# Context attentions of a twelve-part network: values and sums in one product, first scores among the key products

**Profile.** How to read it: one execution, slowest core, us unless ns; L and a number is a source line. 1 busy time by engine, 2 the same in 40 slices (tenths; PEclk the granted TensorE clock), 3 DMA queues, 4 the chain that set the end, 5 groups by cost and what they waited for, 6 DMA issues and landing times.

```text
span 1024.9 us, 25759 instructions
## 1 busy us (share of the span) xinstructions
PE 842.5 (82%) x11422; PEld 511.8 (50%) x11422; DVE 571.7 (56%) x896; ACT 349.0 (34%) x565; POOL 200.0 (20%) x247
## 2 busy tenths in 40 slices
PE   5776889999889997686772378998999765799998
PEld 3635854445756664343341245675666345344443
DVE  2466339853465557638748863456555654706442
ACT  3223136542523332434331132243333241353431
POOL 2107006651134431000004000014443140000000
PEclk8567569999999997788665578999999875799999
DMA  6020020551300000500440004230000210013000
GB/s 219 3 78 3 3 65 1 188 165 39 106 1 3 3 3 4 184 2 1 166 164 2 2 1 167 68 99 2 2 2 2 95 74 2 22 36 110 21 0 20
DMA packets 22592, 54.46 MB, mean 53 GB/s; under 512 B 4145, under 2 KB 6970, under 8 KB 22226
## 3 DMA queue, kind: packets, MB, share of 16 engines
q1 hardware_dynamic: 22482, 52.82, 15.5%
HBM read 52.19 MB, written 0.62 MB: 52 GB/s over the span
## 4 chain that ended last, share of the span: by engine, by line
PE 66%; DVE 19%; issue 4%; DVEq 3%; ACT 3%; DMA 2%; SPq 1%; POOL 1%; POOLq 0%
PE ps L2341 6%; PE ps L2324 6%; PE ps L1310 5%; PE ps L1277 5%; PE ps L561 5%; PE ps L1225 3%; PE ps L1014 3%; PE ps L993 3%; PE ps L999 3%; PE ps L357 3%; PE ps L403 2%; PE ps L1186 2%; PE ps L1190 2%; PE ps L311 2%; DVE RX L1231 2%
## 5 line engine op out<-in xcount | busy, mean ns | idle before, releaser
L1296 ACT ACTIVATE PTXB<-ps 128x1024 f32<-128x1024 f32 x64 | 65.5, 1024 | 125.3 <-PE ps L1288 63.1
L1231 DVE TENSOR_REDUCE RX<-ps 128x4 f32<-128x1028 f32 x64 | 78.6, 1229 | 46.2 <-PE ps L1225 46.2
L419 POOL TENSOR_TENSOR SHARED<-SCRATCH,CST 128x512 f32<-128x512 f32 x32 | 42.0, 1348 | 191.5 <-DVEq L1979 145.8
L1277 PE MATMUL ps<-SHARED 64*128 64x256 f32 x512 | 72.6, 402 | 2.0 <-ACT PTXB L1296 2.0
L2377 ACT ACTIVATE SHARED<-ps,BIAS 128x512 f32<-128x512 f32 x72 | 49.1, 687 | 61.5 <-PE ps L2341 51.6
L1131 POOL TENSOR_TENSOR SHARED<-SCRATCH 128x512 f32<-128x512 f32 x36 | 50.1, 1410 | 86.3 <-ACT SCRATCH L1049 86.3
L1336 POOL TENSOR_TENSOR SHARED<-SCRATCH,CST 128x1024 f32<-128x1024 f32 x16 | 31.8, 1996 | 172.7 <-DVE SCRATCH L2238 130.2
L2324 PE MATMUL ps<-XN,TURNS 128*128 128x512 f32 x128 | 60.7, 603 | 0.0
L2341 PE MATMUL ps<-SHARED,TURNS 128*128 128x512 f32 x128 | 59.6, 593 | 0.5 <-ACT SHARED L2377 0.5
L1277 PEld LDWEIGHTS ps<-SHARED 64*128 64x128 f32 x512 | 44.7, 186 | 24.2 <-issue 21.5
L369 ACT ACTIVATE SCRATCH<-SCRATCH 128x512 f32<-128x512 f32 x28 | 17.6, 629 | 93.7 <-DVE SCRATCH L379 93.7
(11 more groups left out here) (448 smaller groups left out, 1661.3 us busy)
## 6 DMA issues: line engine op xcount, KB each, us to landing
PTXB<-in_ctx SPq DMA_DIRECT2D x32, 257.0 KB, 2.7
TURNS<-in_l2f_w SPq DMA_DIRECT2D x16, 512.0 KB, 6.7
TURNS<-in_ctx SPq DMA_DIRECT2D x8, 514.0 KB, 4.3
TURNS<-in_ctx_tok SPq DMA_DIRECT2D x8, 512.0 KB, 6.0
TURNS<-in_l3f_w SPq DMA_DIRECT2D x1, 3584.0 KB, 12.6
TURNS<-in_l0f_w SPq DMA_DIRECT2D x2, 1536.0 KB, 7.9
PX<-combine_rows SPq DMA_DIRECT2D x6, 512.0 KB, 4.0
TOK<-combine_rows SPq DMA_DIRECT2D x6, 512.0 KB, 4.9
```

Source lines behind the costliest of these rows:

```text
L419: pool.tensor_tensor(out[:, 4 * t:4 * t + 4, :].rearrange("p b (h q) -> p b h q", h=4), over(tile4(src, t), 2, 4), over(cst("in_four").rea ...
L1231: dve.tensor_reduce(NEGMAX[:, 4 * b:4 * b + 4], ps[:, 0:4, 0:KEYS], AX.X, ALU.max, negate=True).then_inc(sem(n + "_mx"), 1)
L1277: pe.matmul(ps[:, 4 + r, c * 2 * P:(c + 1) * 2 * P], KALL[64 * r:64 * r + 64, b, c * P:(c + 1) * P], QB[64 * r:64 * r + 64, b % 16, :], st ...
L1296: act.activation(PTX[:, b % 2], ps[:, 4:6, :], ACT.Exp).then_inc(sem(n + "_ex"), 1)
```

**Starting point.**

| | us |
|---|---|
| median of three runs | 1024.61 |
| the profiled execution, its own time | 1026.68 |
| span of the profile | 1024.9 |
| TensorE, VectorE, ScalarE, GpSimd busy | 842.5, 571.7, 349.0, 200.0 |
| TensorE busy between 301 and 371 us (loop of the first attention) | 68.82 of 70 |
| TensorE busy between 707 and 777 us (loop of the second) | 69.44 of 70 |
| granted clock of TensorE in both stretches | 1.00 |

**Reference program.**

```python
def _L1_xattn_ref(Q, K, V, mask, wq, bq, wk, bk, wv, bv, wo, bo, wnq, bnq, wnk, bnk, temperature, gamma):
    ...
    q = _split_heads(Q @ wq + bq)
    k = _split_heads(K @ wk + bk)
    v = _split_heads(V @ wv + bv)
    qf = jnp.tanh(q @ wnq + bnq)
    kf = jnp.tanh(k @ wnk + bnk)
    scores = jnp.einsum('bhqd,bhkd->bhqk', qf, kf) / jnp.sqrt(jnp.float32(D_K))
    scores = scores / temperature
    scores = jnp.where(mask == 0, jnp.float32(-1000000000.0), scores)
    attn = jax.nn.softmax(scores, axis=-1)
    ctx = jnp.einsum('bhqk,bhkd->bhqd', attn, v)
    out = ctx.transpose(0, 2, 1, 3).reshape(B, S, D_MODEL) @ wo + bo
    rms = jax.lax.rsqrt(jnp.mean(out * out, axis=-1, keepdims=True) + EPS)
    return out * rms * gamma
...
x = x + _L1_xattn_ref(_layernorm(x, axis=-1), ctx_1024, ctx_1024, mask_1x1xSxS2_ik1, ...)
...
x = x + _L2_attn_ref(_layernorm(x, axis=-1), ...)
...
x = x + _L3_xattn_ref(_layernorm(x, axis=-1), ctx_1024, ctx_1024, ...)   # the same attention: no tanh, no mask, no rms
```

**Change tried.** Values and sums. The values of a batch are stored with two columns of ones amid each 16, so that a weight block of 32 columns holds four heads' share of values and a column of ones; each matmul then streams 64 columns of the exponential instead of 128, and the second product with ones is gone. The number of matmuls stays. The result takes 256 columns of one bank (7) where it took 512 of two. VectorE masks it with two patterns (fours), and one matmul with sum_row brings the sums to their heads' rows.

Order. Six of the key products stand in the layer norm and 26 after the query product, and the first six scores stand among them. The turned maxima lie in bank 6 rather than in the scores' bank 0. The last key's scores come in two halves (iterations 14 and 27). Sums, division and output product go in five pieces, the first over half of the batches, the last over two batches with its fold on VectorE.

The differential attention projects and rotates the keys before the queries, with one product of the keys' rotation on GpSimd and the scale in ScalarE's copy.

```diff
+        "fours": np.where(c2 < P, p % 32 // HD == c2 // 32, p % 32 == SUM_ROW[c2 % P // 32]),
+        "sum_row": (p // 32 == c // 32) & (p % 32 == SUM_ROW[c % 32 // HD]),
...
+            if b == 0:
+                dve.memset(VALL[:, :, :, 16:18], 1.0)
+            two = ps[:, 6 + b % 2, 0:2 * P].rearrange("p (x u d) -> p x u d", x=8, u=2)
+            dve.tensor_copy(VALL[:, b, :, 0:16], two[:, :, 0])
+            dve.tensor_copy(VALL[:, b, :, 18:34], two[:, :, 1]).then_inc(sem(n + "_vev"), 1)
...
-            if b >= 5 and b % 4 == 1:
-                pe.wait_ge(sem(n + "_ng"), since(n + "_ng", (b - 1) // 4))
+            if b == 5:
+                pe.wait_ge(sem(n + "_ng"), since(n + "_ng", 1))
...
+        def turn_at(k):
+            return ps[:, 0, 3 * P:4 * P] if k == 0 else ps[:, 6, 0:P]
         def turn_tensor(pe, n, k):
             pe.wait_ge(sem(n + "_pt"), since(n + "_pt", k + 1))
-            pe.wait_ge(sem(n + "_mx"), since(n + "_mx", min(4 * k + 5, B)))
-            pe.matmul(ps[:, 0, 3 * P:4 * P], MAXP[:, k % 2, :], IDB[:], start=True, stop=True).then_inc(sem(n + "_tu"), 1)
+            if k == 0:
+                pe.wait_ge(sem(n + "_mx"), since(n + "_mx", 5))
+            if k == 1:
+                pe.wait_ge(sem(n + "_vev"), since(n + "_vev", B))
+            if k == 4:
+                pe.wait_ge(sem(n + "_el"), since(n + "_el", 1))
+            if k == 5:
+                pe.wait_ge(sem(n + "_dr"), since(n + "_dr", 1))
+            pe.matmul(turn_at(k), MAXP[:, k % 2, :], IDB[:], start=True, stop=True).then_inc(sem(n + "_tu"), 1)
...
-            bank = 6 + m % 2
             pe.wait_ge(sem(n + "_ex"), since(n + "_ex", b + 1))
             if b == 0:
                 pe.wait_ge(sem(n + "_vev"), since(n + "_vev", B))
-            if b % 2 == 0 and m >= 2:
-                pe.wait_ge(sem(n + "_fx"), since(n + "_fx", m - 1))
-            for x in range(2):
-                for c in range(2):
-                    for g in range(4):
-                        lhs = VALL[:, b, c * P + 32 * g:c * P + 32 * g + 32] if x == 0 else cst("ones")[:, 0:32]
-                        i = pe.matmul(ps[32 * g:32 * g + 32, bank, 2 * x * P + s:2 * x * P + s + P], lhs,
-                                      PTX[:, b % 2, g // 2, c * 2 * P + g % 2 * P:c * 2 * P + g % 2 * P + P],
-                                      start=(s == 0 and x == 0 and c == 0), stop=(c == 1), skip_group_check=True)
+            if b % 2 == 0 and m >= 1:
+                pe.wait_ge(sem(n + "_fx"), since(n + "_fx", m))
+            for c in range(2):
+                for u in range(2):
+                    for t in range(4):
+                        at = c * 2 * P + t % 2 * P + 64 * u
+                        i = pe.matmul(ps[32 * t:32 * t + 32, 7, s + 64 * u:s + 64 * u + 64], VALL[:, b, 4 * c + t, 2 * u:2 * u + 32],
+                                      PTX[:, b % 2, t // 2, at:at + 64],
+                                      start=(s == 0 and c == 0 and u == 0), stop=(c == 1), skip_group_check=True)
             i.then_inc(sem(n + "_od"), 1)
...
-            dve.tensor_tensor(OUTS[:, m % 2, :].rearrange("p (x c) -> p x c", x=4),
-                              ps[:, 6 + m % 2, :].rearrange("p (x c) -> p x c", x=4),
-                              over(cst("in_four"), 1, 4), ALU.mult).then_inc(sem(n + "_fx"), 1)
+            dve.tensor_tensor(OUTS[:, m % 2, :].rearrange("p (x s c) -> p x s c", x=2, s=2),
+                              over(ps[:, 7, 0:2 * P].rearrange("p (s c) -> p s c", s=2), 1, 2),
+                              over(cst("fours").rearrange("p (x c) -> p x c", x=2), 2, 2), ALU.mult).then_inc(sem(n + "_fx"), 1)
...
+            bank = 0 if h else 6
             pe.wait_ge(sem(n + "_pr"), since(n + "_pr", 1))
-            pe.wait_ge(sem(n + "_nt"), since(n + "_nt", 1))
-            pe.wait_ge(sem(n + "_ng"), since(n + "_ng", 8))
-            pe.matmul(ps[:, h, :], cst("same_head"), half(A0, h), start=True, stop=False, skip_group_check=True)
+            pe.wait_ge(sem(n + "_nt"), since(n + "_nt", h + 1))
...
-        PIECES = ((0, 8), (8, 16), (16, 24), (24, 28), (28, B))
-        def finish_vector(dve, n, x):
-            c = slice(PIECES[x][0] * Q, PIECES[x][1] * Q)
-            h = PIECES[x][0] // 16
-            dve.wait_ge(sem(n + "_el"), since(n + "_el", h + 1))
-            dve.wait_ge(sem(n + "_yo"), since(n + "_yo", PIECES[x][1] // 2))
-            dve.tensor_tensor(A4[:, c], A4[:, c], A5[:, c], ALU.add)
-            dve.wait_ge(sem(n + "_tl"), since(n + "_tl", h + 1))
-            dve.tensor_tensor(A3[:, c], A3[:, c], A1[:, c], ALU.add)
-            dve.drain()
+        PIECES = ((0, 16, 6, 2, 0), (16, 24, 1, 3, 0), (24, 28, 1, 3, 256), (28, 30, 1, 3, 384), (30, B, 0, 6, 0))
+        def piece(x):
+            return slice(PIECES[x][0] * Q, PIECES[x][1] * Q)
+        def projected(x):
+            a, b, _, bank, at = PIECES[x]
+            return ps[:, bank, at:at + (b - a) * Q]
+        def sums_tensor(pe, n, x):
+            a, b, bank = PIECES[x][0:3]
+            if x == 1:
+                pe.wait_ge(sem(n + "_mx"), since(n + "_mx", B))
+            if x in (2, 3):
+                pe.wait_ge(sem(n + "_dr"), since(n + "_dr", x))
+            if x == 4:
+                pe.wait_ge(sem(n + "_el"), since(n + "_el", 2))
+            pe.wait_ge(sem(n + "_yo"), since(n + "_yo", b // 2))
+            pe.matmul(ps[:, bank, 0:(b - a) * Q], cst("sum_row"), A4[:, a * Q:b * Q],
+                      start=True, stop=True).then_inc(sem(n + "_dn"), 1)
+        def sums_vector(dve, n, x):
+            a, b, bank = PIECES[x][0:3]
+            dve.wait_ge(sem(n + "_el"), since(n + "_el", b // 17 + 1))
+            dve.wait_ge(sem(n + "_dn"), since(n + "_dn", x + 1))
+            dve.tensor_tensor(A4[:, piece(x)], ps[:, bank, 0:(b - a) * Q], A5[:, piece(x)], ALU.add).then_inc(sem(n + "_dr"), 1)
+            dve.drain()
+        def share_gpsimd(pool, n, x):
+            pool.drain()
+            pool.tensor_tensor(A3[:, piece(x)], A3[:, piece(x)], A1[:, piece(x)], ALU.add).then_inc(sem(n + "_pf"), 1)
+        def share_vector(dve, n, x):
+            dve.wait_ge(sem(n + "_tl"), since(n + "_tl", 2))
+            dve.tensor_tensor(A3[:, piece(x)], A3[:, piece(x)], A1[:, piece(x)], ALU.add)
+            dve.drain()
+        def divide_vector(dve, n, x, a, b):
+            c = slice(a * Q, b * Q)
             dve.reciprocal(A4[:, c], A4[:, c])
             dve.drain()
-            dve.tensor_tensor(A2[:, c], A3[:, c], A4[:, c], ALU.mult).then_inc(sem(n + "_att"), 1)
-        SEGMENTS = ((0, 12), (12, 24), (24, B))
-        EARLY_SCORES = {25: 0, 26: 1, 27: 2, 28: 3, 29: 4}
-        def ctx_tensor(pe, n, wk, wv, masked):
+            if x < 4:
+                dve.wait_ge(sem(n + "_pf"), since(n + "_pf", x + 1))
+            m = dve.tensor_tensor(A2[:, c], A3[:, c], A4[:, c], ALU.mult)
+            if b == PIECES[x][1]:
+                m.then_inc(sem(n + "_att"), 1)
+        def fold_vector(dve, n):
+            m = B // 2 - 1
+            c = slice(2 * m * Q, B * Q)
+            four = OUTS[:, m % 2, :].rearrange("p (x h c) -> p x h c", x=4, h=4)
+            two = SUMS[:, m % 2, :].rearrange("p (x h c) -> p x h c", x=4, h=2)
+            dve.drain()
+            dve.tensor_tensor(two, four[:, :, 0:2], four[:, :, 2:4], ALU.add)
+            dve.drain()
+            dve.tensor_tensor(SCRATCH[:, 3:5, c].rearrange("p x (b q) -> p x b q", b=2),
+                              two[:, :, 0].rearrange("p (x b) q -> p x b q", x=2),
+                              two[:, :, 1].rearrange("p (x b) q -> p x b q", x=2), ALU.add).then_inc(sem(n + "_yo"), 1)
+            dve.drain()
+        def out_tensor(pe, n, wo, x):
+            pe.wait_ge(sem(n + "_att"), since(n + "_att", x + 1))
+            pe.matmul(projected(x), wo, A2[:, piece(x)], start=True, stop=True).then_inc(sem(n + "_ou"), 1)
+        SEGMENTS = ((0, 3), (3, 6), (6, B))
+        EARLY_SCORES = {11: 0, 14: 1, 17: 2, 20: 3, 24: 4, 30: 5}
+        FIRST_TURN = 28
+        def ctx_tensor(pe, n, wk, wv, wo, masked):
             pe.wait_ge(sem(n + "_q0"), since(n + "_q0", 2))
             for b in range(*SEGMENTS[2]):
                 kv_tensor(pe, n, wk, wv, b)
                 if b in EARLY_SCORES:
                     scores_tensor(pe, n, masked, EARLY_SCORES[b])
-            turn_tensor(pe, n, 0)
-            scores_tensor(pe, n, masked, 5)
+                if b == FIRST_TURN:
+                    turn_tensor(pe, n, 0)
             for i in range(B + 1):
                 if i < B:
                     turned_tensor(pe, n, masked, i)
...
                     values_tensor(pe, n, i - 1)
                 if i + LAG < B:
                     scores_tensor(pe, n, masked, i + LAG)
-                if i in (27, 28):
-                    last_scores_tensor(pe, n, masked, i - 27)
+                if i in (14, 27):
+                    last_scores_tensor(pe, n, masked, i // 27)
```

(152 more changed lines are left out.)

43 lines of the change are left out of this document (12 added, 31 removed), and 4 rows, old and new, of the table FAMILIES.

**Outcome.** The edit saved 3.8% of the run time.

The changed kernel takes 986.18 us, the median of four runs (980.43 to 991.17), against 1023.77 us before: ratio 0.962, 95% interval [0.958, 0.967], 37.6 us less. The prediction was 981, between 966 and 999.

A forecast was written before the change was run, and what follows sets the result against it. TensorE was taken to set the pace in the attentions' steady loops. Savings of 26 (loop), 12 (ahead), 7 (end) and 5 us (differential attention) sum to 50, discounted to 44: 981 us predicted, between 966 and 999.

The forecast's parts named there:

- the one named first: Attention loops: value products with sums from a spare row stream 64 columns instead of 128, 1.01 us taken as 0.5.
- The loop's pace: Steady loop of each context attention: period from 3.04 to about 2.55 us, 0.5 us in 26 batches, 26 us in all.
- the round through the exponential: Attention loop: TensorE needs the 1.02 us exponential's end before its next 1.38 us; scores and values (1.15) just cover it.
- the sum: Predicted savings of loop, stretch ahead, end and differential attention together: 50 us, discounted to 44.
- The last six batches: End of each attention's loop: batches without scores, held by ScalarE, save little.
- the sums' own product: End of each attention: the sums' own products cost 1.5 us each, taken off the gain there.
- Ahead of the loop: Before each attention's first exponential: six key and value products there, the other 18 later; 6 us less each, 12 in all.
- The end: End of each attention: halves, earlier divisions, smaller last piece save perhaps 5 us, less 1.5 for sums; 7 in all.
- The differential attention: Differential attention: keys first lets the spread that feeds the first scores overlap the query work, about 5 us.
- The way to a slower kernel: Half-width matmuls cost as before in weight loads; VectorE stalls TensorE in key products and at the end: 1032 us; slower 0.03.
- the discount of 6 us: Whole sum: 50 us of savings lowered to 44 for VectorE's extra copies and crowded last iterations.

**Why the prediction was right, and where its terms were off.**

The kernel went from 1023.8 to 986.2 us; 981 was predicted, with 966 to 999 as the range. The main cause is the one named first: the products of the exponential with the values, which set the pace together with the other matmuls of TensorE, stream half as many columns. With each column streamed twice and nothing else changed the kernel took 1007.4 us, 10.5 us more in each of the two attentions, so this alone is 21.2 of the 37.6 us. With the other parts undone one at a time it took 991.6 (old order of the key products), 990.4 (old differential attention) and 992.1 (first half divided and put out at the end); the intervals of these three overlap that of the changed kernel, and only the stretches of the profile, given below, tell them from it.

- **The loop's pace, right in its cause, three quarters of the size.** The product of values and sums was taken to fall from 1.01 to 0.5 us per batch, because the columns halve. It fell to 0.58: 32 records, 18 ns each, where 128 columns took 32 ns each. The batch went from 3.04 to 2.66 us in the second attention and from 2.95 to 2.56 in the first, so 26 batches save about 10 us in each attention, 20 of the 26 us that were said. Two things were mis-sized. One is the product itself (0.58 for 0.5). The other is the round through the exponential, which was said to be just covered: its parts, 1.02 us of exponential and 1.38 of key-query products and maxima, make 2.40, but the round takes 2.66, so some 0.26 us pass at the two changes of engine. In the first attention the key-query products now begin at 312.54, 0.15 us after the exponential's end. The Trainium skill, TensorEngine Tiling (Array Packing), section Performance Considerations, puts the overhead of a matmul at about 60 cycles and says that one of a single column takes as long as one of 60; at 2.4 GHz that is an estimate of 25 ns, or 0.80 us for the 32. Here four column tiles work beside one another at 18 ns, so the measurement decides; by that page only half of the 0.43 us would have come.

- **Missing: the turns of the maxima.** About 4 us more came from a place that no term of the sum had. Groups of four batches, which also hold a turn of the maxima, shrank from 12.30 to 10.36 us and from 12.54 to 10.77, more than four plain batches do. With the turned maxima in one of the scores' banks TensorE waited at the turn for VectorE's reduction of 1.21 us (339.73 to 340.94, the turn at 341.07); with another bank the chain of waits has the turn straight behind the product before it (308.65). With the turns 26 batches save about 12.6 and 11.5 us, 24 of the 26 us in all. The new bank was not tried alone.

- **The last six batches, right in size, not by the reason given.** They were said to be held by ScalarE and to save little: from the 27th exponential to the last the first attention went from 17.0 to 15.6 us. But of these five steps two held a half of the last key's scores (4.8 and 4.5 us) and now one does (5.0); it is the half that was moved away that gave the 1.4 us.

- **Missing: what was moved into the loop.** From the first exponential to the last the loops shrank by 8.5 and 7.5 us, not by 12.6 and 11.5. The first half of the last key's scores, which lay near the end, now stands in the middle of the loop, where TensorE has no gap: the step that holds it takes 6.4 and 6.2 us where a plain one takes 2.6. No term of the sum had this; the sums' own product (1.0 us) had been put down under the end. Of the 3.9 and 3.6 us too many, 2.3 and 2.0 are the products of these scores, which the end no longer holds, and 1.6 in each attention are a collision: VectorE's cast of 64 columns waited for a GpSimd operation of 2.00 us. With GpSimd's operation one iteration later the cast took 0.20 us and the step 4.8 and 4.6 us. The Trainium skill, SBUF — State Buffer, section Who interferes with whom, says that such a cast and a GpSimd instruction can contend for one pair of ports and that the later one is blocked until the other has finished. The trace agrees: the cast started at 324.66, after GpSimd's operation (324.40), and ended at 326.44, where that operation ended at 326.40.

- **Ahead of the loop, right in sign, half the size.** With 18 of the 24 key and value products moved from the layer norm to behind the query product, 6 us less were said for each attention; 2.9 and 2.8 came, and with the old order both were lost again (46.2 and 44.3 us). The query product did come early (9.9 us after the layer norm's start, where it had been 25.8), but the 26 products and six scores behind it keep TensorE busy for 28.0 us, and the layer norm with six products is not as short as was assumed: in the first attention ScalarE's two table loads of 1.28 us each are on the path between the two threes of products.

- **The end, right, undersized.** Earlier divisions in halves and a smaller last piece, less the sums' own products, were said to give 7 us in both attentions together, and 10.6 came (15.5 to 10.0 and 11.1 to 6.0 us). The reason given, reciprocals of VectorE ahead of the last mask, holds for at most about half: with the first half's division, output product and addition back at the end the two stretches took 13.2 and 7.9 us. The smaller last piece is left as the cause of the other half, and was not tried alone.

- **The differential attention, right.** With the keys rotated before the queries 5 us less were said, 4.4 came, and 4.7 went again when its old order was put back. The first scores came 7.2 us earlier, the second only 5.6: VectorE was still rotating the queries, and beside GpSimd's spread two of its products took 1.75 us each where three of four had taken 0.68 before.

- **The way to a slower kernel** (weight loads as dear as the columns, VectorE stalling the key products with its split copies) did not happen: from the first of the 26 key products to the last TensorE runs without a gap (28.01 us busy of 28.01, from 260.69), and the two copies take 0.29 and 0.28 us within a product's 0.88.

The sum was 50 us, discounted to 44. The stretches gave 36.7: 6.3 us fewer ahead of the loops and 10.0 fewer in them (6 by the plain batches, less 4 that the turns gave, and 8 by what was moved there), 3.6 more at the end, and 0.6 fewer in the differential attention. That 986 came so near 981 is in part luck: the discount of 6 us was meant for VectorE's copies and last iterations, and what it covered was work moved into the loop.

**What to carry to other kernels.**

When an engine runs back to back, take the gain from its own row: fewer columns in the same number of matmuls moved the time almost one for one, while moving work that it has to do anyway gave half of what was hoped. Look for the next limit as well, with the time that passes between engines in it: here one step without the shortened product had shown it beforehand. Work that is moved from the end into such a loop is not free there, and it needs its own term in the sum: its full length on the engine that sets the pace, and every wait that it puts in front of that engine. Where VectorE and GpSimd work at the same time, look in the timeline for an operation of VectorE that is several times as long as its like ones.

**What the runs showed of the hardware.**

Two executions of untouched code can differ by more than a small change is worth. In the expert part before the second attention the profile of the kernel before has a gap of TensorE of 3.15 us that the profile puts down to nothing it shows, and after it 6.0 us at the lower clock; the kernel after has neither, at the same place. Windows of the kernel before (us, busy time of PE, PEld, DVE, ACT, POOL, granted clock, DMA share, GB/s):

```profile
619.10:631.50 12.40, 11.45 (x385) 8.51 (x385) 3.99 (x15) 4.76 (x12) 0.00 (x0) 1.00 0.65 223
631.50:634.70 3.20, 0.07 (x2) 0.00 (x0) 0.00 (x0) 0.15 (x1) 0.00 (x0) 0.85 0.76 278
634.70:640.70 6.00, 5.99 (x84) 3.60 (x83) 1.33 (x5) 0.38 (x1) 0.00 (x0) 0.51 0.30 100
640.70:650.00 9.30, 9.30 (x198) 5.92 (x194) 3.72 (x14) 1.92 (x5) 0.00 (x0) 1.00 0.26 65
```

A stall of 3.2 us was followed by 6.0 us at a granted clock of 0.51, 1.2 GHz, and then 2.4 GHz again. Stall and low clock are about 6 of the 7.4 us by which the stretch differs (67.2 against 59.8): 3.15 us of stall, and 6.0 us for products that take 3.2 elsewhere in the same part (an estimate from the chain of waits). All five experiments have such a gap in this part, of 1.35 to 2.17 us, and only behind the longest of these the clock fell too (0.57 from 616 to 620 us, with the old differential attention). What the stalls waited for stays open. A high DMA rate alone is not it: DMA moved 278 GB/s in the stall and 366 from 630 to 632 us, but 384 in the changed kernel from 600 to 602, with TensorE busy throughout.

The same wait need not bring the same clock. In the second attention's loop TensorE waits 1.79 us for VectorE's reduction ahead of the first half of the last key's scores. In the profile of the changed kernel the granted clock stayed at 1.00 behind it. In those with the old order of the key products and with the first half's division at the end the wait is as long, and 3.4 us at a granted clock of 0.51 and 0.50 followed (720.3 to 723.7 and 718.0 to 721.4): the step took 7.8 us there and 6.2 in the changed kernel.
